# Attention kernel: biases moved into the final sums, late weights queued later, maxima kept in one part

## The edit

- The bias products leave unit 0. `project_out` begins each final tile with one product of gates (gate_st) and biases (bo_st), both laid out anew, so that the halves of 64 rows each hold two heads' parts; the gates' parts are written by eight VectorE operations instead of four. `add_bias` is gone, and x_sb is stored to base_d before unit 0.
- The output weights wo_raw are queued after unit 13's weights have been spread, inside unit 14; the first half of the base rows is fetched after unit 15's last small transfers of the loop instead of in unit 14.
- The row maxima are kept in one part, not in two (hi and lo); the product that subtracts them has one row of -1 for each half.
- The maxima of unit 1 use the rotation over three banks, as all later units do.
- The gates are compared head by head in 14 VectorE operations that use is_ge or is_gt by the order of the heads, instead of two large VectorE and two large GpSimd operations; they stand behind the maxima of unit 0.
- All value tiles stand before the transposes of the gates. GpSimd's first sum waits for the stored gates.
- 15 identity products stand before the wait for the second half of x^T.

```diff
-            if v < 2:
+            if v == 0:
                 return unit_half(psM, m % 2)
...
             fetch_v(1)
+            sp.wait_ge(x1_done, NT // 2)
+            sp.wait_ge(x1b_done, G - NT // 2)
+            sp.dma_start(base_d, x_sb[:, :, :]).then_inc(base_stored, 16)
             sp.wait_ge(gate_stored, 16)
             for u in range(U):
-                if u == U - 2:
-                    sp.wait_ge(qk_done, NH * U)
-                    for part in range(2):
-                        sp.dma_start(wo_raw[part * DH:(part + 1) * DH, :, :], wo2.rearrange("h d c -> d h c")).then_inc(wo_landed, 16)
-                    sp.wait_ge(base_stored, 16)
-                    sp.dma_start(base0[:, :, :], base_d[:, 0:NT, :]).then_inc(base_fetched, 16)
                 if u:
...
                     spread(u - 1)
+                if u == U - 2:
+                    sp.wait_ge(qk_done, NH * U)
+                    for part in range(2):
+                        sp.dma_start(wo_raw[part * DH:(part + 1) * DH, :, :], wo2.rearrange("h d c -> d h c")).then_inc(wo_landed, 16)
                 if u + 2 < U:
...
                         copy_k_lo(u + 2, half)
-                if u == 0:
-                    sp.wait_ge(base_done, G // 2)
-                    sp.dma_start(base_d, x_sb[:, :, :]).then_inc(base_stored, 16)
+            sp.wait_ge(base_stored, 16)
+            sp.dma_start(base0[:, :, :], base_d[:, 0:NT, :]).then_inc(base_fetched, 16)
             sp.wait_ge(wo_hi_done, 4)
...
             pool.wait_ge(bo_split, 1)
-            nc.gpsimd.tensor_tensor(bo_st[DH:P, :, :], bo_raw[DH:P, :, :], bo_st[DH:P, :, :], ALU.subtract).then_inc(bo_split, 1)
-            pool.wait_ge(bo_split, 2)
+            for half in range(2):
+                low = slice(half * DH + DH // 2, (half + 1) * DH)
+                nc.gpsimd.tensor_tensor(bo_st[low, :, :], bo_raw[low, :, :], bo_st[low, :, :], ALU.subtract).then_inc(bo_split, 1)
+            pool.wait_ge(bo_split, 3)
             for g in range(NT // 2, G):
...
-            ahead = xn[:, 0:4, :].rearrange("p g c -> p (g c)").rearrange("p (g h k) -> p g h k", h=H, k=H)
-            tied = xn[:, 4:8, :].rearrange("p g c -> p (g c)").rearrange("p (g h k) -> p g h k", h=H, k=H)
-            pool.wait_ge(rank_step, 2)
-            nc.gpsimd.tensor_tensor(tied, tied, before[:, :, :].unsqueeze(1).broadcast_to([P, G, H, H]), ALU.mult).then_inc(rank_step, 1)
-            pool.wait_ge(rank_step, 3)
-            nc.gpsimd.tensor_tensor(ahead, ahead, tied, ALU.add).then_inc(rank_step, 1)
             for r in range(G // 4, G // 2):
...
-            def split_max(v):
+            def join_max(v):
                 dve.wait_ge(max_found, NH * NT * (v + 1))
-                dve.reduce_max(top_max[:, :, :], row_max[:, :, :, :], AX.X).then_inc(max_split, 1)
-                dve.wait_ge(max_split, 3 * v + 1)
                 if v:
...
                     dve.wait_ge(max_turned, v)
-                dve.tensor_scalar(max_parts[:, :, 0, :], top_max[:, :, :], -1.0, None, ALU.mult).then_inc(max_split, 1)
-                dve.wait_ge(max_split, 3 * v + 2)
-                dve.scalar_tensor_tensor(out=max_parts[:, :, 1, :], in0=top_max[:, :, :], scalar=-1.0, in1=max_parts[:, :, 0, :],
-                                         op0=ALU.mult, op1=ALU.subtract).then_inc(max_split, 1)
+                dve.reduce_max(top_max[:, :, :], row_max[:, :, :, :], AX.X).then_inc(max_joined, 1)
...
                            AX.X).then_inc(logits_summed, 1)
+            first_maxima(4)
             dve.wait_ge(gate_exp, 1)
...
             dve.reciprocal(g_sig[:, :, :], g_exp[:, :, :]).then_inc(gate_step, 1)
-            ahead = xn[:, 0:4, :].rearrange("p g c -> p (g c)").rearrange("p (g h k) -> p g h k", h=H, k=H)
-            tied = xn[:, 4:8, :].rearrange("p g c -> p (g c)").rearrange("p (g h k) -> p g h k", h=H, k=H)
-            other = g_sig[:, :, :].unsqueeze(2).broadcast_to([P, G, H, H])
-            own = g_sig[:, :, :].unsqueeze(3).broadcast_to([P, G, H, H])
-            dve.wait_ge(xn_turned, G // 4)
-            dve.wait_ge(gate_step, 2)
-            dve.tensor_tensor(ahead, other, own, ALU.is_gt).then_inc(rank_step, 1)
-            dve.tensor_tensor(tied, other, own, ALU.is_equal).then_inc(rank_step, 1)
-            first_maxima(4)
             keep_lo(1, 0)
             first_maxima(2)
+            join_max(0)
+            dve.wait_ge(gate_step, 2)
+            dve.wait_ge(ahead_cleared, 1)
+            for h in range(H):
+                for others, comes_before in ((slice(0, h), ALU.is_ge), (slice(h + 1, H), ALU.is_gt)):
+                    if others.stop > others.start:
+                        dve.tensor_tensor(ahead[:, :, h, others], g_sig[:, :, others],
+                                          g_sig[:, :, h:h + 1].broadcast_to([P, G, others.stop - others.start]),
+                                          comes_before).then_inc(rank_step, 1)
             keep_lo(1, 1)
-            split_max(0)
-            dve.wait_ge(rank_step, 4)
-            dve.reduce_sum(g_rank[:, :, :], ahead, AX.X).then_inc(gate_step, 1)
+            dve.wait_ge(rank_step, 2 * (H - 1))
+            dve.reduce_sum(g_rank[:, :, :], ahead[:, :, :, :], AX.X).then_inc(gate_step, 1)
             dve.wait_ge(gate_step, 3)
...
-            dve.tensor_tensor(g_unit[:, :].rearrange("p (h g) -> p g h", h=H), g_rank[:, :, :], g_sig[:, :, :], ALU.mult).then_inc(gate_step, 1)
+            dve.tensor_tensor(g_sig[:, :, :], g_rank[:, :, :], g_sig[:, :, :], ALU.mult).then_inc(gate_step, 1)
             dve.wait_ge(gate_step, 5)
-            gates4 = g_unit[:, :].rearrange("p (h q j) -> p q j h", h=H, j=QUAD)
-            for twice in range(2):
-                dve.tensor_copy(g_parts[:, :, twice, :, 0, :], gates4).then_inc(gate_step, 1)
-            dve.wait_ge(gate_step, 7)
-            for twice in range(2):
-                dve.tensor_tensor(g_parts[:, :, twice, :, 1, :], gates4, g_parts[:, :, twice, :, 0, :], ALU.subtract).then_inc(gate_step, 1)
+            dve.tensor_copy(g_unit[:, :].rearrange("p (h g) -> p g h", h=H), g_sig[:, :, :]).then_inc(gate_step, 1)
+            def gates_of(half):
+                return g_sig[:, :, :].rearrange("p (b f t j) h -> p f b t (j h)", b=B, f=2, j=2)[:, half]
+            def parts_of(half, twice, part):
+                return g_parts[:, :, half, twice, part, :, :].rearrange("p (b t) j h -> p b t (j h)", b=B)
+            for half in range(2):
+                for twice in range(2):
+                    dve.tensor_copy(parts_of(half, twice, 0), gates_of(half)).then_inc(gate_step, 1)
+            dve.wait_ge(gate_step, 10)
+            for half in range(2):
+                for twice in range(2):
+                    dve.tensor_tensor(parts_of(half, twice, 1), gates_of(half), parts_of(half, twice, 0), ALU.subtract).then_inc(gate_step, 1)
             def split_wo(n):
...
                 dve.tensor_tensor(o_lo[:, b, h, :], o_raw[:, w % 2, :], o_hi[:, b, h, :], ALU.subtract).then_inc(o_done, 1)
-            def add_bias(r):
-                dve.wait_ge(bias_done, r + 1)
-                two = x_sb[:, 2 * r:2 * r + 2, :]
-                dve.tensor_tensor(two, unit_half(psO, 1).rearrange("p (g c) -> p g c", c=C), two, ALU.add).then_inc(base_done, 1)
...
-            BIAS_AT = (4, 6, 8, 10, 12, 14)
             for u in range(U - 1):
...
                     find_max(u + 1, m)
-                    if u == 0 and m in BIAS_AT:
-                        add_bias(BIAS_AT.index(m))
                     if m == 3 and u > 1:
...
                         weigh(u - 1)
-                split_max(u + 1)
-                if u == 0:
-                    add_bias(6)
-                    add_bias(7)
+                join_max(u + 1)
                 for half in range(NH):
...
             pe.matmul(psO[:, HALF:HALF + C], ones_row[:, :], bv_sb[:, :], start=False, stop=True).then_inc(v1_done, 1)
+            keep_busy(15, bank(3)[:, 0:P])
             pe.wait_ge(xT_in[1], 16)
...
-                if p == 0:
-                    if v:
-                        pe.wait_ge(max_kept, v)
-                    if v != 1:
-                        pe.wait_ge(lo_kept, NH * (v + 1) if v == 0 else NH * v + 1)
-                elif v < 2:
-                    pe.wait_ge(max_found, NH * NT * v + 2 * p)
+                if v == 0:
+                    if p == 0:
+                        pe.wait_ge(lo_kept, NH)
+                    else:
+                        pe.wait_ge(max_found, 2 * p)
+                elif p == 0:
+                    pe.wait_ge(max_kept, v)
+                    if v >= 2:
+                        pe.wait_ge(lo_kept, NH * v + 1)
                 else:
...
                         pe.wait_ge(lo_kept, NH * (v + 1))
+                    if p == 1 and v == 1:
+                        pe.wait_ge(gate_kept, 1)
                     pe.wait_ge(max_found, NH * NT * v + 2 * p - 1)
...
-                pe.wait_ge(max_split, 3 * (v + 1))
```

(97 more changed lines are left out.)

## The program it belongs to

```python
x = x + cross(layernorm(x), ctx)          # one head of 256, 64 keys: queries from x, keys and values from ctx
xn = layernorm(x)
s = sigmoid(xn @ Ws)                       # 8 gates for each row
vals, idx = top_k(s, 3)                    # the other five gates become 0 -> scores
q = xn @ Wq; k, v = split(xn @ Wkv)        # 8 heads of 64
out = softmax(q k^T / 8) v                 # per batch and head, over 1024 keys
proj = einsum('bhtd,hde->bhte', out, Wo) + bo[None, :, None, :]
x = x + einsum('bhte,bth->bte', proj, scores)
```

## Baseline

| what | value |
|---|---|
| median time of 3 runs | 470.06 us (469.69 to 470.36) |
| profiled execution, its time | 473.17 us |
| profiled execution, its span | 471.3 us |
| TensorE (PE) busy | 443.0 us, 94% |
| VectorE (DVE) busy | 321.1 us, 68% |
| GpSimd (POOL) busy | 301.6 us, 64% |
| ScalarE (ACT) busy | 213.1 us, 45% |
| mean granted TensorE clock | 0.975 of full speed |

### One profiled run, no edit

One profiled execution on the slowest core, in us unless ns is written; L12 is line 12 of the kernel. 1 busy time (PEld: TensorE's weight loads), 2 busy tenths in 40 slices (PEclk: granted clock), 3 DMA queues, 4 the chain that ended last, 5 costly groups with the idle time before them and its releaser, 6 DMA issues.

```text
span 471.3 us, 7610 instructions
## 1 busy us (share of the span) xinstructions
PE 443.0 (94%) x2873; PEld 267.9 (57%) x2873; DVE 321.1 (68%) x558; ACT 213.1 (45%) x303; POOL 301.6 (64%) x166
## 2 busy tenths in 40 slices
PE   7888998986999999999999999999999999969997
PEld 6776665644555555555555555555555555524596
DVE  4666677556567778767679666787676696685532
ACT  2335662522545355555545454455455453536300
POOL 3372314574398969869896989698698969680000
PEclk9778999997999999999999999999999999989999
DMA  8700423610622212221222122122212121800332
GB/s 279 238 9 1 134 75 84 203 43 1 225 56 65 56 47 69 63 47 45 48 62 52 60 67 58 45 60 62 48 47 46 55 58 48 203 23 3 112 115 90
DMA packets 30438, 36.55 MB, mean 78 GB/s; under 512 B 13377, under 2 KB 20034, under 8 KB 30018
## 3 DMA queue, kind: packets, MB, share of 16 engines
q1 hardware_dynamic: 28000, 31.15, 23.6%
q0 software_dynamic: 1152, 4.19, 2.9%
q10 hardware_dynamic: 1250, 0.72, 0.5%
HBM read 18.95 MB, written 8.52 MB: 58 GB/s over the span
## 4 chain that ended last, share of the span: by engine, by line
PE 81%; DVE 8%; DMA 5%; ACT 3%; issue 2%; SPq 1%; DVEq 0%; ACTq 0%
PE psO L1367 22%; PE psS L1340 16%; PE psM L1216 7%; PE psM L1191 6%; PE psS L1351 5%; PE psO L1191 5%; PE psO L1216 3%; PE psS L1242 3%; DMA xnT<-in_x_t_dram 3%; DVE row_max L915 3%; PE psS L1391 2%; PE psO L1381 2%; PE psM L1121 1%; PE psM L1391 1%; DMA den<-den_sb 1%
## 5 line engine op out<-in xcount | busy, mean ns | idle before, releaser
L511 POOL TENSOR_TENSOR acc<-acc,prob 128x1024 f32<-128x1024 f32 x90 | 218.4, 2427 | 16.1 <-ACT prob L732 3.5
L732 ACT ACTIVATE prob<-psS 128x1024 f32<-128x1024 f32 x128 | 131.4, 1027 | 108.6 <-PE psS L1351 108.6
L915 DVE TENSOR_REDUCE row_max<-psM 128x1 f32<-128x512 f32 x186 | 123.1, 685 | 69.7 <-PE psM L1216 37.4
L1367 PE MATMUL psO<-prob,v_raw 128*64 128x512 f32 x512 | 118.6, 606 | 0.0
L1367 PEld LDWEIGHTS psO<-prob,v_raw 128*64 128x64 f32 x512 | 34.3, 138 | 66.7 <-issue 60.8
L511 POOL TENSOR_TENSOR acc<-prob 128x1024 f32<-128x1024 f32 x15 | 35.9, 2391 | 49.9 <-ACT prob L732 49.9
L1351 PE MATMUL psS<-max_rows,max_ones 64*128 64x512 f32 x256 | 51.3, 389 | 0.0
L1340 PE MATMUL psS<-qk_hi 64*128 64x512 f32 x128 | 50.5, 395 | 0.4 <-ACT prob L732 0.4
L1340 PE MATMUL psS<-qk_hi,k_hi 64*128 64x512 f32 x128 | 50.5, 395 | 0.0
L1216 PE MATMUL psM<-k_hi,qk_hi 64*128 64x512 f32 x100 | 49.7, 497 | 0.6 <-DVE row_max L915 0.4
L1340 PE MATMUL psS<-qk_hi,k_lo 64*128 64x512 f32 x128 | 50.0, 391 | 0.0
(11 more groups left out here) (190 smaller groups left out, 779.7 us busy)
## 6 DMA issues: line engine op xcount, KB each, us to landing
k_hi<-qk_hi SPq DMA_DIRECT2D x32, 128.0 KB, 2.2
k_lo<-qk_lo SPq DMA_DIRECT2D x32, 128.0 KB, 2.3
v_d<-xnT POOLq DMA_DIRECT2D x8, 512.0 KB, 3.8
v_raw<-v_d SPq DMA_DIRECT2D x16, 256.0 KB, 2.9
wide<-weight_d SPq DMA_DIRECT2D x32, 128.0 KB, 2.8
x_sb<-in_x_dram SPq DMA_DIRECT2D x4, 512.0 KB, 8.1
xnT<-in_x_t_dram SPq DMA_DIRECT2D x2, 1024.0 KB, 11.7
base_d<-x_sb SPq DMA_DIRECT2D x1, 2048.0 KB, 6.8
```

The lines of the kernel that those rows point to most:

```text
L511: nc.gpsimd.tensor_tensor(acc[:, u % 2, :], *ins, ALU.add).then_inc(sum_done, 1)
L732: act.activation(prob[:, s % NPB, :], psS[:, s % 2, :], ACT.Exp, scale=SCALE).then_inc(exp_done, 1)
L915: dve.reduce_max(row_max[:, g, tile, half:half + 1], max_bank(v, m), AX.X).then_inc(max_found, 1)
L1367: mm = pe.matmul(unit_half(psO, 0)[rows(half), :], v_raw[u % NS][:, t, :], unit_half(prob[:, (NT * u + t) % NPB, :], half), start=(t == 0) ...
```

## On the chip

The edit saved 4.2% of the run time.

The changed kernel takes 450.1 us (median of four executions, 448.01 to 452.78) beside 469.88 us for the kernel before (four executions): 0.9584 of its time, 95% interval 0.9531 to 0.9637.

What follows compares the result with a forecast made beforehand. The prediction took the kernel as bound by TensorE, busy 94% of the span but not everywhere. Its terms summed as 470.1 - 12.5 + 1 - 5 - 2.5 + 1 = 452 us, range 446 to 459.

Steps and rivals of the forecast that it cites:

- the largest term: Unit 0, first of 16 head units: 12.5 us gained by taking out the bias work and using three-bank rotation of maxima.
- the extra 12.6 us is bias work: Unit 0 lasts 34.1 us against 21.5 us for each of units 1 to 13; bias work was named as the reason.
- the wait of 3.32 us: Unit 0: the last wait for VectorE to add a bias product before the bank is free again.
- the projections run at the lower clock: Unit 0: the projections behind the last bias wait run at the lower clock, counted within the extra 12.6 us.
- 5 us were forecast: Unit 14: estimated gain from weights queued after small transfers and no split of maxima, with slower matmuls after the gap.
- The first step: Unit 14: late weights queued ahead make the denominators' transfer take 5.46 us, holding the weights' multiply and the maxima.
- The identity products: At 20 to 28 us, fifteen products fill a 2 us wait for x^T, where the granted clock is 0.50: 2.5 us gained.
- if the clock stays up, 20 to 30 us shortens: Early stretch after the x^T wait: it shortens, but VectorE and ScalarE soon take over, so 2.5 us was taken.
- The gate comparisons: Ahead of unit 0: the gate chain, now later on VectorE, gives back about 1 us.
- The final sums: At the end: the sixteen bias products move there, at 0.06 us a product, costing 1 us more.

## Looking back

### Why the prediction was right, and which steps were not

The forecast was 452 us, from 446 to 459; the kernel took 450.1 us. Direction, range and the largest term held, but four steps under the sum did not hold as they were put.

**The main cause is unit 0, the first of the sixteen head units.** It shrank from 34.46 to 21.18 us, 13.3 of the 20.3 us by which the profiled span fell. The forecast had 12.5 us, so the size was good. The step that failed is its reason: "the extra 12.6 us is bias work". With the bias products and additions left out of the kernel before, and nothing else changed, the unit took 24.90 us: bias work accounts for 9.6 us. With the maxima of unit 1 put back from three PSUM banks in rotation into two in the changed kernel it took 24.98 us: the third bank accounts for 3.7 to 3.8 us. With two banks TensorE could write a pair of maximum blocks only after VectorE had read both of the pair before, and pairs came 1.88 us apart, in a unit without any bias product too. The bank became free because the bias sums left it, so both gains are of one move, but they are two mechanisms. The kernel with the bias work left out took 0.9815 of the time before (0.9745 to 0.9885), which shows the larger part on the whole kernel as well.

The 9.6 us are more than products and additions. The steps between pairs of maximum blocks took 2.47 us instead of 1.88 us, 3.3 us over the unit. From the last pair to the projections it was 6.3 us instead of 2.0 us, and within this the forecast read the wait of 3.32 us as one for VectorE's bias addition. That addition stood behind the splitting of the maxima into two parts, and 2.18 us of the wait were one small splitting operation that was held until GpSimd's addition ended (the lines are in the last section). Without the bias work a splitting operation was held as well, for 1.69 us, but the projections no longer waited behind it. That the projections run at the lower clock was right: the twelve products took 4.78 us instead of 2.86 us. What dropping the split would gain in unit 0 while the bias work stays was not run.

**Unit 14, the last but one: 5 us were forecast, and the profiled executions show 5.9 us, but that agreement is in good part luck.** The forecast named two causes: large weights ahead of a small transfer, which "holds the weights' multiply and the maxima behind it", and the splitting of the maxima. The first step failed. The slow transfer, 5.46 us, is mostly hidden by value products: the changed kernel with the large transfers put back early still needed only 20.22 us for the unit, and the kernel before with only the transfers moved took 1.0032 of its time (0.9986 to 1.0078). What cost time in the profiled execution of before was that two small VectorE operations, the multiply at 413.15 us and the splitting at 419.17 us, were held for 2.03 and 1.60 us until GpSimd's addition ended. TensorE waited 2.2 and 2.5 us behind them and then ran value products at a granted clock of 0.66.

How much that costs differs between executions. The eight profiles give for unit 14:

| transfers | maxima | what else | unit 14, us |
|---|---|---|---|
| early | split | the kernel before | 26.01 |
| early | split | the kernel before without bias work | 21.28 |
| late | split | the kernel before, transfers moved | 22.90 |
| early | one part | the changed kernel, transfers put back | 20.22 |
| late | one part | the changed kernel twice, and with two banks | 20.11, 20.13, 20.13 |
| late | one part | the changed kernel without the identity products | 20.45 |

Where the multiply met the change from one addition to the next and the clock stayed up, the old order needed 21.28 us. There the whole change is worth 1.2 us, the length by which TensorE waited more for the split maxima (1.82 us instead of 0.65 us). Where the clock fell behind that wait as well, the split cost 2.8 us (22.90 us instead of 20.11 us). No kernel with the split alone taken out was run, and how often an execution of the kernel before takes 26 and how often 21 us is open.

The Trainium skill, "SBUF — State Buffer", section "SBUF: two separate sides", states that VectorE, in an operation with two SBUF inputs or in a two-port mode, and GpSimd take turns on a shared port pair as an exclusive lock, held for a whole instruction. The traces agree: in the kernel before the multiply with two SBUF inputs ended with the addition, at 415.2 us, while the maxima, which read PSUM, took 0.67 to 0.69 us whatever GpSimd did.

**The identity products: 2.5 us were forecast, nothing was measured.** The step "if the clock stays up, 20 to 30 us shortens" held only in part: in the profiled execution after, the clock was 1.00 there and fell to 0.66 from 30 to 40 us, and the first projection came 0.2 us earlier. Without the fifteen products the kernel took 450.09 us, beside 451.66 us for the changed kernel on the same chip: not slower, though intervals of about 3 us to either side overlap. The step took the 2 us gap for granted: in a second execution of the changed kernel there was none, and the products took 3.3 us at the low clock ahead of the next one (19.81 to 23.07 us).

**The gate comparisons: 1 us was to be lost ahead of unit 0, and that was the wrong sign.** From the first projection to unit 0 the kernel now takes 42.05 us (43.10 to 85.15) instead of 44.16 us (43.31 to 87.47). The forecast costed the chain of gates to its end, but not what had stood behind its beginning. The chain of waits of before shows it:

```profile
69.85 0.96 DVE g_sig L956
70.91 1.22 DVE xn L964
72.13 1.14 DVE xn L965
73.27 1.21 DVE row_max L915 x2
74.52 0.50 PE psM L1216 x2
```

Reciprocal and two large comparisons held the maxima that TensorE waited for, 2.3 us of idle time at the longest. After, four maxima go first, the fourteen comparisons take 2.01 us in all, and the gates are still ready before the last value product ends. The other profiles agree on the sign: the stretch took 44.16 to 45.88 us in the three kernels with the old order and 40.52 to 42.05 us in the five with the new one, with the clock of those stretches in it. No run put the comparisons back alone, and the late transposes of the gates and GpSimd's later first sum are in the same stretch, so which of them gives how much is not shown.

**The final sums: 1 us forecast, 1.1 us measured** from unit 15's first product that subtracts maxima to the end, 0.9 us of it by eight tiles that are 0.11 us longer.

The errors partly cancelled in the two profiled executions: 0.8 us too little for unit 0, 0.9 us too little for unit 14 and about 3 us too little for the gates, against about 2.3 us too much for the identity products. That leaves 20.3 us by the profiled spans instead of the 18 us of the sum.

### What to carry to other kernels

When a side job leaves a PSUM bank, price the bank separately from the work: here a third bank for the main loop was worth 3.7 us of 13.3 us, and one step of the old first unit that had no side job, from 87.47 to 89.35 us, the same 1.88 us, would have told it. Before moving a large transfer behind a small one, look whether anything waits behind the small one that is not already covered. A one-off gap behind a tiny VectorE operation is worth checking against GpSimd's timeline: if both end together, the length is the neighbour's, and it will differ with the phase. Such a gap is no safe gain: the last but one unit took 26.01 us in one execution and 21.28 us in another with the same order of work there.

### What the runs showed of the hardware

- The 128x8 operations of VectorE that split the maxima took 0.17 us or lasted until GpSimd's running addition ended. In unit 0 of before (timeline, GpSimd and VectorE):

```profile
104.70 7.40 POOL L511 TENSOR_TENSOR acc<-acc,prob 128x1024 f32<-128x1024 f32 x3 [2.78 <-ACT prob L732]
...
109.94 2.18 DVE L927 SCALAR_TENSOR_TENSOR max_parts<-top_max,max_parts 128x8 fp32r<-128x8 f32 x1
```

  The additions end at 112.10 us, the small operation at 112.12 us.
- The clock of the first 60 us differs between executions of one kernel, and the span with it. Of the kernel before, executions with a mean clock of 0.971 had spans of about 470 us, those with 0.982 about 465 us, though two with 0.985 had 466.0 and 467.5 us; of the changed one, 1.000 goes with 446.0 us and 0.987 with 450.6 and 451.0 us. Fifteen identity products in one 2 us gap did not take this spread away: a second execution with them had a clock of 0.77 from 20 to 30 us. The Trainium skill, "TensorE: Matmul & The Clock Gate", section "Part 1: The HAM clock gate (the "warmup" mystery)", states that the gate's watch runs free of the kernel's start, so that the point of change varies. The windows agree that it varies (from 20 to 30 us the changed kernel had 1.00 in one execution and 0.77 in another); why it does, they do not show.
- Two idle stretches of 2.2 and 2.5 us within 8 us, in unit 14 of before, were followed by a granted clock of 0.66 from 421 to 426 us, that is a part of the time at the lower level of 1.2 GHz. With the transfers moved alone a single idle stretch of 1.77 us was followed by 0.66 from 420 to 425 us; without the bias work one of 1.82 us at the same place was not, and the clock stayed at 1.00. After the change TensorE idled for 0.65 us there and stayed at 1.00, its 2.4 GHz.
